# Two attention layers on a feature map: another order of searches and VectorE work in the rounds, and another layout of the two gates

### What does this kernel compute?

```python
sp = einsum('bchw,nc->bnhw', x, Wsp) + bsp              # 8 heads
m = sigmoid(sp); mg = adaptive_avg_pool2d(m, 7, 7) > 0.5 # mask, spread back to 32 x 32
pooled = x.mean(axis=(2, 3))
cw = sigmoid(relu(pooled @ Wse1.T + bse1) @ Wse2.T + bse2)
xf = (x * cw).transpose(0, 2, 1)                        # (B, N, C)
Q, K, V = heads_split(xf @ Wq.T + bq), heads_split(xf @ Wk.T + bk), heads_split(xf @ Wv.T + bv)
w = softmax(Q @ K.T / d ** 0.5 + (1 - mf_n * mf_m) * -1e9)
y = layernorm(xf + (w @ V) @ Wo.T + bo) * gamma + beta
# layer 1: q, k (32 a head, plus PE), v by 1x1 convolutions of y
out = softmax(q.T @ k / sqrt(32), axis=queries) @ v
out = conv(mish(conv(out, W1, b1)), W2, b2) + y
```

### What does the change do?

In the rounds: unit 1's eight searches are spread 2, 3, 3 over rounds 0 to 2 instead of 3, 3, 2, and each search gets a named place in its round (ahead of the scores, between them, behind them, inside the projection, last). VectorE evicts a round's projection of queries or keys behind the last maximum instead of before it, except in the rounds that close a sum; the last of the three operations on `z` (`scale_heads`) goes behind the last maximum of its round, and `heads_low` into the next round. In the last unit VectorE adds tiles 4 to 7 instead of 2, 4, 6, 7, and the splits of the later weights, the normalised halves and the residuals are moved by a round or within it.

At the start: the pixel gate is computed with 64 pixels to a partition (16 matmuls of 64 columns for a chunk of channels instead of 4 of 256), the channel gate's first layer is computed in all four quarters of the array, its second layer reads the four quarters of the rows, and the last chunk's mean is shared by ScalarE and VectorE. `se1` goes ahead of the last chunk of `sp`, and the reciprocal of the pixel gate behind that of the channel gate.

```diff
+SUM_ROUNDS = [c for c, w in CLOSING.items() if w[0] == 'z']
-for _r, _c in enumerate((0, 0, 0, 1, 1, 1, 2, 2)):
+for _r, _c in enumerate((0, 0, 1, 1, 1, 2, 2, 2)):
     SEARCHES[_c].append((1, _r))
...
+PLACES = {c: ("between", "last") if c % 4 == 3 else ("ahead", "last") for c in range(ROUNDS) if SEARCHES[c]}
+PLACES[1], PLACES[2] = ("between", "inside", "last"), ("ahead", "behind", "last")
-WORK, BANK = [("sp",), ("se1",), ("se2",)], ...
+WORK, BANK = [("se1",), ("sp",), ("se2",)], ...
-HIGHS = {14: (0, 1), 15: (2, 3), 18: (4, 5), 22: (6, 7), 27: (8, 9), 28: (10, 11)}
-LOWS = {15: (0, 1), 16: (2, 3), 19: (4, 5), 23: (6, 7), 28: (8, 9), 29: (10, 11)}
+HIGHS = {14: (0, 1), 15: (2, 3), 18: (4, 5), 22: (6, 7), 26: (8, 9), 27: (10, 11)}
+LOWS = {15: (0, 1), 16: (2, 3), 19: (4, 5), 23: (6, 7), 27: (8, 9), 28: (10, 11)}
-DVE_ADDS = [s for s in range(STEPS) if s % NT in ((2, 4, 6, 7) if s // NT == UNITS - 1 else (7,))]
+DVE_ADDS = [s for s in range(STEPS) if s % NT in ((4, 5, 6, 7) if s // NT == UNITS - 1 else (7,))]
...
# TensorE, gates
-                    for c in range(CC):
+                    for c in chunks:
                         pe.wait_ge(x_in[c], 16)
+                        for r in range(4):
+                            for q in range(4):
+                                mm = pe.matmul(dst[DQ * q:DQ * q + DQ, 0:D], wsp[:, c, 3 - r:3 - r + DQ],
+                                               xraw[:, c, (4 * q + r) * D:(4 * q + r + 1) * D],
+                                               start=c == 0 and r == 0, stop=c == CC - 1 and r == 3)
...
+                    for n in range(CC + 1):
                         for q in range(4):
-                            mm = pe.matmul(dst[DQ * q:DQ * q + DQ, 0:N // 4], wsp[:, c, :], ...)
+                            mm = pe.matmul(dst[SE * q:SE * q + SE, 0:1], wse1[:, min(n, CC - 1), :], pooled[:, n:n + 1],
+                                           start=n == 0, stop=n == CC)
...
-                        mm = pe.matmul(dst[:, c:c + 1], wse2[:, c * P:(c + 1) * P], hid0[:], start=True, stop=True)
+                        own = slice(c * SE, (c + 1) * SE)
+                        mm = pe.matmul(ps_t[c // 2][:, c % 2, 0:1], wse2[own, :], hid0[own, :], start=True, stop=True)
...
-            do(("sp",))
+            do(("sp",), chunks=range(CC - 1))
             do(("se1",))
+            do(("sp",), chunks=(CC - 1,))
             do(("se2",))
# TensorE, rounds
-                if hunted and c % 4 != 3:
-                    search(*hunted[0])
+                search_at("ahead")
                 scores(2 * c)
-                if hunted and c % 4 == 3:
-                    search(*hunted[0])
-                for unit, r in hunted[1:-1]:
-                    search(unit, r)
+                search_at("between")
                 scores(2 * c + 1)
+                search_at("behind")
                 if c in LATE:
-                    do(LATE[c])
-                if hunted:
-                    search(*hunted[-1])
+                    do(LATE[c], after=lambda n: search_at("inside") if n == 1 else None)
+                search_at("last")
# ScalarE, rounds
+                if c == 29:
+                    exps(2 * c)
                 for work in closing(c - 1):
                     if work[0] in ("z", "lv"):
                         evict(work)
-                exps(2 * c)
-                if c == 28:
-                    normal_high(0, 1)
+                if c != 29:
+                    exps(2 * c)
...
-                if c - 27 in range(3):
-                    normal_high(0, (0, 2, 3)[c - 27])
+                for o in {27: (0,), 28: (1, 2), 29: (3,)}.get(c, ()):
+                    normal_high(0, o)
# VectorE, rounds
-                    dve.tensor_tensor(src, stage[:], src, ALU.mult).then_inc(m_ok, 1)
+            def scale_heads(i):
+                src = bank[BANK["z", i]]
+                dve.wait_ge(zn_ok, i + 1)
+                dve.wait_ge(stage_ok, i + 1)
+                dve.tensor_tensor(src, stage[:], src, ALU.mult).then_inc(m_ok, 1)
...
                 if hunted:
                     search(*hunted[0])
+                if r == 2 and i:
+                    heads_low(i - 1)
...
-                if c in LATE:
+                bank_is_due = c in LATE and (LATE[c][0] == "wo" or c in SUM_ROUNDS)
+                if bank_is_due:
                     evict(LATE[c])
                 if hunted:
                     search(*hunted[-1])
+                if c in LATE and not bank_is_due:
+                    evict(LATE[c])
+                if r == 1 and i:
+                    scale_heads(i - 1)
...
-                if r == 1 and i:
-                    heads_low(i - 1)
+                if c == 30:
+                    for o in range(CC):
+                        residual(1, o)
...
-                if c >= 30:
-                    for o in range(2 * c - 60, 2 * c - 58):
-                        residual(1, o)
# VectorE, gates
             pool(2)
+            pool(CC)
+            dve.wait_ge(work_ps, NUMBER["se2",] + 1)
+            for n in range(2):
+                bias = consts[:, PACK_AT["bse2"] + 2 * n:PACK_AT["bse2"] + 2 * n + 2]
+                ins = dve.tensor_tensor(sez[:, 2 * n:2 * n + 2], ps_t[n][:, :, 0], bias, ALU.add)
+            ins.then_inc(sez_ok, 1)
             dve.wait_ge(ge_ok, 1)
             link(dve.tensor_scalar(gate[:], gate[:], 1.0, None, ALU.add))
-            dve.reciprocal(gate[:], gate[:]).then_inc(ga_ok, 1)
...
             dve.reciprocal(cw[:], sez[:]).then_inc(cw_ok, 1)
+            dve.reciprocal(gate[:], gate[:]).then_inc(ga_ok, 1)
```

More of the change, by code:

```diff
@@ L57 @@
 PACK_PARTS = (("bq", CC), ("bk", CC), ("bv", CC), ("bo", CC), ("bse2", CC), ("gamma", CC), ("beta", CC), ("bqk1", CC),
-              ("b1", CC), ("b2", CC), ("bq_odd", CC), ("bk_odd", CC), ("bsp", 1), ("bse1", 1), ("w_sp", CC * DQ), ("w_se1", CC * SE), ("ident", P))
+              ("b1", CC), ("b2", CC), ("bq_odd", CC), ("bk_odd", CC), ("bsp", 1), ("bse1", 1), ("w_sp", CC * (DQ + 3)), ("w_se1", CC * SE), ("ident", P))
 PACK_AT, PACK = {}, 0
@@ L114 @@
              **{("v1", m): b for m, b in enumerate(("T00", "T01", "T10", "T11"))}, ("z", 7): "S0", ("lm", 1): "S1", ("lv", 1): "S0"}
-WORK, BANK = [("sp",), ("se1",), ("se2",)], {("sp",): "F", ("se1",): "O", ("se2",): "T10"}
+WORK, BANK = [("se1",), ("sp",), ("se2",)], {("sp",): "F", ("se1",): "O", ("se2",): "T10"}
 for _n, _w in enumerate(PRE):
@@ L240, in build @@
     lsum, rs = at("channel_sum", "ln", [P, HALF]), at("deviation_inverse", "ln", [P, HALF])
-    wse2, gate = at("w_se2", "ln", [SE, C], offset=0), at("gate", "ln", [P, N // 4], offset=2048)
+    wse2, gate = at("w_se2", "ln", [P, P], offset=0), at("gate", "ln", [P, D], offset=2048)
     rows, cells = at("rows", "ln", [HEADS, G, W], offset=4096), at("cells", "ln", [HEADS, G, G], offset=5120)
@@ L246, in build @@
     nbsp, eps, qk_scale = (at(n, "misc", [P, 1]) for n in ("bsp_minus", "eps", "qk_scale"))
-    pooled, sez, cw = (at(n, "misc", [P, CC]) for n in ("pooled", "se_z", "channel_gate"))
-    hid0 = at("se_hidden", "misc", [SE, 1])
+    pooled = at("pooled", "misc", [P, CC + 1])
+    sez, cw = (at(n, "misc", [P, CC]) for n in ("se_z", "channel_gate"))
+    hid0 = at("se_hidden", "misc", [P, 1])
     nmax = [at(f"max_minus{i}", "misc", [P, 2 * QT]) for i in range(2)]
-    nrow = [at(f"max_row{i}", "misc", [2 * QT, P], F32R) for i in range(2)]
+    nrow = [at(f"max_row{i}", "n", [2 * QT, P], F32R) for i in range(2)]
     assert used["misc"] <= 4064, used["misc"]
@@ L506, in _ @@
             for q in range(4):
-                sp.dma_start(grid[:, q * N // 4:(q + 1) * N // 4], gate[DQ * q:DQ * q + HEADS, :]).then_inc(grid_in, 16)
+                sp.dma_start(grid[:, q * N // 4:(q + 1) * N // 4].rearrange("h (r n) -> h r n", n=D),
+                             gate[DQ * q:DQ * (q + 1), :]).then_inc(grid_in, 16)
             for work in DIRECT[:3]:
@@ L553, in _ @@
                     load_keys(7)
-                if c == 25:
+                if c == 24:
                     sp.wait_ge(t_ps, 6 * NT)
@@ L650, in do @@
                     pe.wait_ge(const_in, 16)
-                    for c in range(CC):
+                    for c in chunks:
                         pe.wait_ge(x_in[c], 16)
-                        for q in range(4):
[L654 to L660, removed]
+                        for r in range(4):
[3 more added lines that the diff above has]
+                                               start=c == 0 and r == 0, stop=c == CC - 1 and r == 3)
+                elif kind == "se1":
+                    pe.wait_ge(pool_even, 3)
+                    pe.wait_ge(pool_odd, 2)
+                    for n in range(CC + 1):
+                        for q in range(4):
+                            mm = pe.matmul(dst[SE * q:SE * q + SE, 0:1], wse1[:, min(n, CC - 1), :], pooled[:, n:n + 1],
+                                           start=n == 0, stop=n == CC)
```

(57 more changed lines are left out.)

### What does the profiler show before the change?

How to read it: one execution, slowest core, us unless ns; L and a number is a source line. 1 busy time by engine, 2 the same in 40 slices (tenths; PEclk the granted TensorE clock), 3 DMA queues, 4 the chain that set the end, 5 groups by cost and what they waited for, 6 DMA issues and landing times.

```text
span 492.7 us, 5393 instructions; the slowest of 8 cores (487.4 to 492.7 us)
## 1 busy us (share of the span) xinstructions
PE 454.3 (92%) x1888; PEld 276.6 (56%) x1888; DVE 307.0 (62%) x390; ACT 235.8 (48%) x349; POOL 210.9 (43%) x167
## 2 busy tenths in 40 slices
PE   2699987999999999999998979998999999999997
PEld 0488865655565545665553457786433333337885
DVE  2797664356455668456766747854888878872222
ACT  1763232334353555316567512512678787875400
POOL 9253302624627499757987500000244444248000
PEclk9999998999999999999999989998999999999999
DMA  8722015149231505080302001488547060000012
GB/s 199 252 66 59 22 47 155 49 100 223 57 97 44 150 17 134 1 180 17 118 2 64 0 1 43 144 198 216 143 124 159 22 151 2 0 0 1 0 69 103
DMA packets 18153, 42.26 MB, mean 86 GB/s; under 512 B 2744, under 2 KB 3032, under 8 KB 17350
## 3 DMA queue, kind: packets, MB, share of 16 engines
q1 hardware_dynamic: 18126, 41.91, 33.0%
HBM read 28.00 MB, written 11.67 MB: 81 GB/s over the span
## 4 chain that ended last, share of the span: by engine, by line
PE 74%; DVE 12%; DMA 5%; issue 4%; ACT 3%; SPq 1%; POOL 0%; ACTq 0%; DVEq 0%; POOLq 0%
PE ps_t L614 16%; PE ps_of L614 16%; PE ps_of L869 11%; PE ps_of L781 6%; DVE max_minus L1269 6%; PE ps_s L747 6%; PE ps_t L854 4%; PE ps_t L765 4%; PE ps_t L766 4%; PE ps_s L854 2%; PE ps_s L614 2%; DMA x_raw<-in_x 2%; DMA ks<-queries_keys 1%; PE ps_of L694 1%; DMA queries_keys<-part_low 1%
## 5 line engine op out<-in xcount | busy, mean ns | idle before, releaser
L1593 POOL TENSOR_TENSOR prob_sum<-prob_sum,prob 128x1024 f32<-128x1024 f32 x37 | 88.5, 2392 | 48.4 <-ACT prob L1003 42.1
L1269 DVE TENSOR_REDUCE max_minus<-ps_s 128x1 f32<-128x1024 f32 x64 | 78.1, 1221 | 39.5 <-PE ps_s L747 39.5
L1003 ACT ACTIVATE prob<-ps_t 128x1024 f32<-128x1024 f32 x64 | 63.3, 1025 | 73.3 <-PE ps_t L766 72.4
L1639 POOL TENSOR_TENSOR vs<-values,zinv 128x128 f32<-128x128 f32 x32 | 13.2, 411 | 123.2 <-DVE zinv L1496 123.2
L781 PE MATMUL ps_of<-prob,values 128*64 128x512 f32 x256 | 61.8, 604 | 0.0
L869 PE MATMUL ps_of<-prob,vs 128*64 128x512 f32 x256 | 61.5, 604 | 0.0
L614 PE MATMUL ps_of<-x_high,w_qk 128*128 128x512 f32 x160 | 56.3, 418 | 2.8 <-DVE x_low L1322 2.8
L1491 DVE TENSOR_REDUCE max<-ps_t 128x1 f32<-128x1024 f32 x43 | 51.5, 1217 | 7.8 <-PE ps_t L854 7.8
L1119 ACT ACTIVATE prob<-ps_t,max 128x1024 f32<-128x1024 f32 x43 | 48.0, 1117 | 17.0 <-DVE max L1491 16.8
L765 PE MATMUL ps_t<-qa,ka 128*128 128x512 f32 x128 | 52.0, 406 | 2.2 <-ACT prob L1003 2.0
L747 PE MATMUL ps_s<-ka,qa 128*128 128x512 f32 x128 | 42.7, 415 | 9.9 <-DVE max_minus L1269 9.9
(11 more groups left out here) (187 smaller groups left out, 747.5 us busy)
## 6 DMA issues: line engine op xcount, KB each, us to landing
queries_keys<-part_high SPq DMA_DIRECT2D x16, 256.0 KB, 2.8
queries_keys<-part_low SPq DMA_DIRECT2D x16, 256.0 KB, 2.9
x_raw<-in_x SPq DMA_DIRECT2D x4, 512.0 KB, 8.3
w_qk_raw<-in_w_qk SPq DMA_DIRECT2D x4, 512.0 KB, 12.7
w_v_raw<-in_w_v SPq DMA_DIRECT2D x2, 1024.0 KB, 10.5
qs<-queries_keys SPq DMA_DIRECT2D x16, 128.0 KB, 4.0
ks<-queries_keys SPq DMA_DIRECT2D x16, 128.0 KB, 5.4
w_raw<-in_w SPq DMA_DIRECT2D x2, 1024.0 KB, 7.5
```

The lines of the kernel that those rows point to most:

```text
L1003: act.activation(prob[s % 4][:].rearrange("p j n -> p (j n)"), ps_t[s % 2][:].rearrange("p j n -> p (j n)"), ACT.Exp).then_inc(exp_ok, 1)
L1269: dve.tensor_reduce(nmax[i % 2][:, r:r + 1], ps_s[:], AX_X, ALU.max, negate=True).then_inc(max_ok, 1)
L1593: pool.tensor_tensor(zacc[i % 2][:], prob[(s - 1) % 4][:] if t == 1 else zacc[i % 2][:], prob[s % 4][:], ALU.add).then_inc(zacc_ok, 1)
```

### How long did it take before?

| | |
|---|---|
| median of 3 runs | 493.27 us |
| lowest, highest | 492.54, 508.12 us |
| profiled execution: own time, span of its slowest core | 494.49, 492.7 us |
| busy: TensorE matmul, VectorE, ScalarE, GpSimd | 454.3, 307.0, 235.8, 210.9 us |
| chain that ended last, by engine | PE 74%, DVE 12%, DMA 5%, issue 4%, ACT 3% |
| granted TensorE clock of the cores, mean | 0.987 to 0.993 |

### Did it help?

New time over old: 0.9702, so faster.

The kernel after takes 478.33 us (median of 4 runs), the kernel before 493.12 us in the same comparison: 14.8 us less, ratio 0.9702 with a 95% interval of 0.968 to 0.9724. The highest value of either kernel (508.12 us before; 500.21 us after, with two cores at a granted clock of 0.93 to 0.94) is an execution in the chip's slower state and is left out of the ratio, not out of the median.

What follows compares the result with a forecast made beforehand. TensorE, busy 92% of the span, was taken as the bound. Terms 8.8 + 1.5 + 3.5 + 1 + 0.5 = 15.3 us, three quarters taken, 11.5 us, gave 481.8 us; range 476 to 488.5 us in 8 cases of 10.

Steps and rivals of the forecast that it cites:

- a round's own of 0.75 us: First attention's rounds: VectorE must evict a projection, 0.75 us in the chain, before it takes the next maximum.
- 8.8 us taken for these waits: TensorE's waits for VectorE's maxima in the rounds: about 3 of 9.9 and 1.9 us stay, 8.8 us go.
- sum of 10.3 us with the clock: Rounds: 8.8 us of waits for maxima plus 1.5 us on the projection behind the long stop.
- 1.5 us for the clock behind the long stop: Projection behind the long stop: 4.28 us where its like takes 2.74; without the stop another 1.5 us goes.
- 2.0 us at ScalarE's exponentials: TensorE's waits for exponentials: ScalarE's new order gives back 1 of the 2.0 us.
- all of it back: End of the rounds: the last sum's 3.5 us wait goes entirely with the last four adds on VectorE.
- 4.5 were forecast for its waits: Last unit: 3.5 us at the last sum plus 1 us at ScalarE's exponentials.
- 0.5 us taken: Start: second gate layer, 1.84 us, runs four ways at once; only 0.5 us counted because small matmuls are added before it.
- feared series of small matmuls: Start: the small gate matmuls run in series and cost 2 us.
- the discount: Whole sum: three quarters of 15.3 us taken, 11.5 us, since some waits will come back elsewhere.
- way to the slower side: Gate matmuls in series cost 2 us; later scaling and evictions hold ScalarE and the shared bank as searches stopped before: 495 us.

### Why was the prediction right where it was, and where it fell short?

The prediction was 481.8 us, between 476 and 488.5, with faster by over 2% the likeliest outcome. The time is 478.33 us: inside the range, 3.5 us under the point.

**The main cause is the one that was named.** TensorE waited 11.8 us of the rounds for VectorE's maxima, and waits 2.9 us now. With only the rounds' change the kernel took 483.31 us, 9.7 of the 14.8 us won; the spread of the first searches alone gave 5.5 us (487.56 us) and VectorE's order alone 4.2 us (488.85 us). They add up because in the main they take different waits: the spread puts a second score tile and a projection ahead of the second search, where TensorE had stood for 2.5 us, and the order takes VectorE's evictions of the rounds' projections, and the last operation on a sum, out from between a search and its maximum. At the 2.5 us stop VectorE's eviction is another one, that of the last keys projected ahead of the rounds (1.51 us), and not a round's own of 0.75 us, by which the forecast explained all these waits; the change leaves it in its place, and with VectorE's order alone the stop stayed. That VectorE is as busy as before (304.0 us for 307.0) does not matter: its work went behind the maximum, not away.

**The 8.8 us taken for these waits were right**, at 11.8 less 2.9. So was the sum of 10.3 us with the clock: the stretch from the end of the first projections to the last maxima went from 187.9 to 178.0 us on the mean of the cores, 9.9 us.

**The 1.5 us for the clock behind the long stop were right for seven of the eight cores.** The forecast read one core: there, TensorE stood 2.5 us, then ran a projection in 4.28 us instead of 2.72, its matmuls at 0.63 us instead of 0.39, the lower of its two clock levels, 1.2 GHz. On the other cores of that execution the same projection took between 2.73 and 4.24 us, but this does not mean that they lost less: on some the slow matmuls lie in the score tiles ahead of the projection, on one behind the next stop, of 2.24 us. Seven cores ran seven or eight matmuls at about 0.63 us and took 48.5 to 48.9 us for the first four rounds; the one core without a slow matmul took 47.2 us. In the kernel after, without these stops, the projection took 2.72 us on seven cores and 2.73 on one, and the first four rounds 40.8 or 40.9 us on each. The spread's own stretch shows it too: 42.7 to 42.9 us on every core with the spread alone, 44.9 to 47.7 with VectorE's order alone, which keeps the stop.

**The last unit gave less than forecast, because of a wait that the sum did not have.** The 3.5 us stop at the last sum did vanish (0.2 us left); before, GpSimd and VectorE took turns at the last adds, the last one ended at 286.46 us, and the sum began at 286.56. Of the 2.0 us at ScalarE's exponentials 1.5 went, where 1 was forecast. But "all of it back" missed that the same change puts GpSimd's split of two weight quarters in front of an add of the unit before: that sum then waits 2.5 us, and TensorE runs at half clock for some matmuls behind it (0.94 granted in the stretch, 1.00 before). So the stretch became only 1.1 us shorter. The stretch behind it was not in the sum at all, and won 2.0 us: before, TensorE came out of the 3.5 us stop at half clock (0.93 granted, 24.3 us on the mean of the cores, 23.8 with the last unit alone undone), now it keeps full clock (1.00, 22.3 us). In all the last unit is worth 3.0 us (481.35 us with it undone), where 4.5 were forecast for its waits. With only the two splits put back where they were, the new wait fell to 0.3 us and the time to 0.9646 of the kernel before, about 475.7 us; the wait at ScalarE's exponentials came back with them, to 1.9 us, so its gain came from the place of the splits.

**The gates gave more than the 0.5 us taken.** The first projection starts at 18.89 us instead of 20.25, 1.4 us earlier, in the traces of the two kernels' slowest cores, and 1.5 us earlier on the mean of the eight. The feared series of small matmuls does not exist. Timeline of the kernel after, the first layer (L674), the last chunk of the pixel gate (L665) and the second layer (L681):

```profile
13.93 0.71 PE L674 MATMUL ps_of<-pooled,consts 128*32 128x1 f32 x40 [1.77 <-ACT x_high L1058]
...
14.46 1.09 PE L665 MATMUL ps_of<-x_raw,consts 128*32 128x64 f32 x32
...
15.47 0.60 PE L681 MATMUL ps_t<-se_hidden,w_se 32*128 32x1 f32 x8
```

Forty records of the first layer take 0.71 us where eight took 0.56, the pixel gate's chunk takes 1.09 us in 32 records where it took 1.08 in eight, and the second layer takes 0.60 us where it took 1.84. The Trainium skill, TensorEngine Tiling (Array Packing), Key Properties, says that different tiles of the array can load weights and multiply in parallel; the first and the last of these rows agree.

The second layer is not the whole of it. VectorE, kernel before; L1309 is the reciprocal of the pixel gate, L1312 the bias added to the second layer's result:

```profile
16.05 1.75 DVE L1309 RECIPROCAL gate<-gate 128x256 f32<-128x256 f32 x1
17.72 0.10 DVE L1312 TENSOR_TENSOR se_z<-ps_t,consts 128x4 f32<-128x4 f32 x1
```

The second layer ends at 17.48 us, and the bias waits until 17.72, behind the reciprocal; six of the eight cores show this. In the kernel after the reciprocal takes 0.52 us on a quarter of the columns and stands behind the channel gate, and the bias is added at 16.14 us. A faster second layer alone would so have left the start nearly where it was; that is read from the trace, and no run takes the parts of the gates one by one.

**The step that failed is the discount.** The terms made 15.3 us; a quarter was taken off because "some of the waits will come back elsewhere, since VectorE does no less work". The measured 14.8 us are nearly the whole sum. One wait did come back, 2.5 us at a sum, but from GpSimd's order and not from VectorE's load, and the gates and the clock behind the last sum, sized too small and left out, made up for it. That the terms come within half a microsecond of the gain is therefore in part luck. The way to the slower side (small matmuls in series, and the shared bank and ScalarE held by the later evictions) did not occur: the rows above show the first part, and in the long run of rounds TensorE's waits for the search and the maxima fell from 5.4 to 2.5 us.

### What carries over to other kernels?

Where the bottleneck engine waits for a result of another engine, ask what that engine does between the operand and the result: work moved behind the result is as good as work removed, up to the time when someone waits for it. A stop of the bottleneck engine costs more than its length where the clock falls with it, so the stretch behind the stop belongs into the sum, and the cores are to be compared over a whole stretch, because the slow matmuls fall on other instructions on each. And moving a helper's work earlier, here GpSimd's splits, is to be checked against what then queues behind it.

### What did the runs show of the hardware?

- One program in one execution, behind the same stops of TensorE of 2.5 and 2.24 us: seven of the eight cores ran seven or eight matmuls at about 0.63 us instead of 0.39, at different places, and one core ran none. The same projection so took 2.73 to 4.28 us.
- An add of 128 x 1024 on VectorE took 2.27 us while GpSimd ran a pair of splits beside it (252.6 to 256.0 us), and that pair took 3.47 us against 2.54 for the pair ahead of it. The eight adds of that kernel with GpSimd idle beside them took 1.21 to 1.25 us. The Trainium skill, GPSIMD Engine Reference, Specifications, says that GpSimd shares its interfaces to the on-chip memory with VectorE and names contention with VectorE instructions that have two inputs there; this add has two, and the rows agree.
